# A graph layer on one core: two groups of PSUM copies moved behind the exponentials in ScalarE's queue

**Trace summary.** How to read it: one execution, slowest core, us unless ns; L and a number is a source line. 1 busy time by engine, 2 the same in 40 slices (tenths; PEclk the granted TensorE clock), 3 DMA queues, 4 the chain that set the end, 5 groups by cost and what they waited for, 6 DMA issues and landing times.

```text
span 359.6 us, 9058 instructions
## 1 busy us (share of the span) xinstructions
PE 329.1 (92%) x2631; PEld 239.1 (66%) x2638; DVE 229.0 (64%) x653; ACT 150.8 (42%) x468; POOL 122.0 (34%) x240
## 2 busy tenths in 40 slices
PE   0999999999999999999899999999999998999920
PEld 0577869996878888767455666566666664567810
DVE  4745767946350541847989776889876666567740
ACT  2355546404042150138043665445465665444610
POOL 8000000004000000715802555565555554454555
PEclk9999999999999999989999999999999999999985
DMA  6971415619999000000526599999999999998005
GB/s 176 297 153 41 129 43 128 170 59 341 387 387 347 1 0 2 1 0 0 195 99 234 206 390 387 384 386 385 387 362 389 386 385 386 386 387 324 6 6 66
DMA packets 52595, 79.09 MB, mean 220 GB/s; under 512 B 3447, under 2 KB 20035, under 8 KB 52548
## 3 DMA queue, kind: packets, MB, share of 16 engines
q1 hardware_dynamic: 51138, 77.09, 61.8%
q0 software_dynamic: 720, 0.64, 1.6%
q10 hardware_dynamic: 690, 0.77, 0.7%
HBM read 77.21 MB, written 1.30 MB: 218 GB/s over the span
## 4 chain that ended last, share of the span: by engine, by line
PE 87%; DVE 5%; issue 2%; POOL 2%; DMA 1%; POOLq 1%; ACT 1%; ACTq 0%; DVEq 0%
PE ps L1289 84%; PE ps L1292 3%; DVE reg L1282 1%; DMA reg<-in_x_dram 1%; POOL reg_w L596 1%; POOL out_dram L607 1%; POOLq L115 1%; DVE acc L850 1%; DVE cols L1151 0%; DVE reg L1145 0%; DVE colp L1157 0%; DVE acc L976 0%; ACTq L615 0%; DVE rank L1142 0%; DVE colp L1153 0%
## 5 line engine op out<-in xcount | busy, mean ns | idle before, releaser
L1289 PE MATMUL ps<-reg 128*64 128x256 f32 (+8 forms) x1444 | 224.7, 311 | 0.6 <-DVE reg L1145 0.2
L1289 PEld LDWEIGHTS ps<-reg 128*64 128x64 f32 (+5 forms) x1446 | 152.5, 142 | 13.1 <-issue 1.3
L1289 PE MATMUL ps<-reg,reg_w 128*64 (+1 forms) x688 | 156.8, 387 | 1.6 <-issue 1.6
L1289 PEld LDWEIGHTS ps<-reg,reg_w 128*64 128x64 f32 (+1 forms) x688 | 94.5, 140 | 51.8 <-issue 8.0
L596 POOL TENSOR_TENSOR reg_w<-reg_w 128x128 f32 x150 | 72.3, 482 | 82.9 <-ACT reg_w L821 74.6
L1237 DVE SCALAR_TENSOR_TENSOR reg_w<-reg_w,nid,reg 128x128 f32 x167 | 64.0, 387 | 33.4 <-PE ps L1289 31.2
L820 ACT COPY reg_w<-ps 64x128 f32<-64x128 f32 x150 | 39.4, 263 | 62.6 <-PE ps L1289 62.6
L1237 DVE SCALAR_TENSOR_TENSOR reg<-reg_w,reg 128x128 f32 x150 | 51.4, 343 | 0.2 <-issue 0.2
L821 ACT COPY reg_w<-ps 64x128 f32<-64x128 f32 x150 | 39.2, 261 | 3.6
L1065 DVE BATCH_NORM_STATS2 stats<-ps 128x6 f32<-128x256 f32 x15 | 6.5, 432 | 29.1 <-PE ps L1289 28.9
L1289 PE MATMUL ps<-reg_w,reg 128*128 128x256 f32 (+2 forms) x106 | 25.0, 367 | 0.0
(11 more groups left out here) (243 smaller groups left out, 283.4 us busy)
## 6 DMA issues: line engine op xcount, KB each, us to landing
reg<-in_L_ffn_w2s_dram SPq DMA_DIRECT2D x127, 512.0 KB, 11.5
reg<-in_edge_attr_dram SPq DMA_DIRECT2D x13, 336.0 KB
reg<-in_L_gnn_Wc_dram SPq DMA_DIRECT2D x3, 512.0 KB, 6.2
reg<-in_L_gnn_Wn_dram SPq DMA_DIRECT2D x3, 256.0 KB, 5.2
out_dram<-acc SPq DMA_DIRECT2D x1, 512.0 KB
reg<-in_edge_attr_dram SPq DMA_DIRECT2D x13, 39.0 KB
reg<-in_L_mix_w_qkv_dram ACTq DMA_DIRECT2D x1, 384.0 KB, 5.3
reg<-in_x_dram ACTq DMA_DIRECT2D x2, 128.0 KB, 2.8
```

Of the source, the lines that this page charges most:

```text
L1289: return e.matmul(to, lhsT, rhs, start=start, stop=stop, skip_group_check=True)
```

**Timings so far.**

- median of 3 runs: 361.56 us (361.46 to 363.37)
- the profiled execution: 361.46 us, span 359.6 us
- TensorE products busy: 329.1 us (92%)
- VectorE, ScalarE, GpSimd busy: 229.0, 150.8, 122.0 us
- mean granted TensorE clock: 0.979 of full speed
- chain that ended last: TensorE 87%, VectorE 5%, issue 2%
- edge products on TensorE in the chain: unbroken from 59.99 to 80.37 us

**Computes.**

```python
xn = _layernorm(x)
for i in range(3):                       # graph network, h = xn at first
    hn = h @ Wn[i] + bn[i]; et = e @ We[i] + be[i]
    s = segment_sum(hn[src] + et, dst); agg = s / max(cnt, 1)
    h = relu(layernorm(concat([hn, agg]) @ Wc[i] + bc[i], gamma[i], beta[i]))
# attention
q, k, v = split(rmsnorm(xn, g_pre) @ w_qkv)
q = softmax(q, over the 32 of a head) * SCALE
k = softmax(concat([mem_k, k]), over nodes)
out = rmsnorm((k @ v.T, applied to q) @ w_out + b_out, g_out) + xn
x = x + h + out
x = x + tree_ffn(layernorm(x))           # w1s (255 x 256), w2s (255 x 256 x 256)
```

**Modification.** In ScalarE's queue, `w12(1)` and `wn_T(2)` go from between the exponentials to behind `features(1)`. No instruction is added, removed or altered, and no other queue changes.

```diff
             raug(1)
             e.wait_ge(v_sub, 1)
             e.activation(qkv[:, :, 0:HID], qkv[:, :, 0:HID], ACT.Exp).then_inc(s_exp, 1)
-            w12(1)
             e.wait_ge(v_sub, 2)
             e.activation(small[0:MEM, 200:200 + HID], small[0:MEM, 200:200 + HID], ACT.Exp).then_inc(s_exp, 1)
-            wn_T(2)
             e.wait_ge(v_sub, 3)
             e.activation(qkv[:, :, HID:2 * HID], qkv[:, :, HID:2 * HID], ACT.Exp).then_inc(s_exp, 1)
             features(1)
+            w12(1)
+            wn_T(2)
             raug(2)
             features(2)
             w12(2)
```

**Estimate beforehand.** The prediction took TensorE, through its float32 products, to set the pace where the change acts. It added 2.0 us for the late w12(2) to 361.56 us, giving 363.6 us, range 362.7 to 364.5.

**Effect.** Change in run time: +0.58%.

The changed kernel takes 362.56 us (median of 20 runs, 360.99 to 365.25) against 360.90 us for the kernel before (median of 20 runs, 359.61 to 363.37). The ratio, which is nearer to that of the means (363.07 and 360.93 us) than to that of the medians, is 1.0058, with a 95% interval of 1.0037 to 1.0079: the change costs about 2.1 us (0.0058 x 360.9). The medians lie only 1.66 us apart, because the executions of the changed kernel fall into two groups, near 361.8 and 364.5 us. The ratios leave out two slow executions of the experiments, of 364.33 and 366.56 us, each over 1.5% above the fastest of its kernel. The profiled execution of the changed kernel took 363.66 us, with a span of 361.8 us.

The account below looks back on a forecast made before the run.

Parts of the forecast that it names:

- Which copy is waited for: At w12(2) on TensorE: it needs the third transposed Wn as weights, whose moved copy runs from 38.29 to 38.85 us.
- How long: At w12(2) on TensorE: start at 38.9 to 39.12 us instead of 36.98, so 1.9 to 2.15 us late.
- upper end: At w12(2): 2.15 us late, with 0.27 us between copy's end and product, as at TensorE's next wait for ScalarE-copied weights.
- Nothing gives it back: Behind w12(2): attention, z2_first, the edge products and the w2s stream all shift, so 2.0 us stays in the sum.
- The way out that it named: Attention stage: TensorE, waiting there for VectorE, closes half of the gap, about 362.5 us; chance of within 0.5%: 0.33.
- The level: Whole kernel: the starting time of 361.56 us, to which 2.0 us was added for 363.6 us.

**Why the prediction was right, and where it missed.**

The main cause is a wait of TensorE for one ScalarE copy. The third transposed Wn is the weights of w12(2), the eight products that multiply it by Wc. It was copied out of PSUM a microsecond before TensorE needed it; behind the exponential of the keys, the features and the two copies of W12 it comes so late that TensorE stands for 1.88 us, and w12(2) ends another 0.27 us later than this. With the wait filled with products of zeros, so that the clock didn't fall there, w12(2) ended 2.15 us late. Over all runs the change costs a factor of 1.0058 (1.0037 to 1.0079), 2.1 us. Lateness is counted in each trace from the last transpose of the keys, as the traces come there at different times.

- **Which copy is waited for: right.** The prediction named the transposed Wn, not the banks of W12. With that copy moved alone TensorE waited 0.91 us for it; with the features put behind it, 1.15 us; with both groups moved, 1.88 us.
- **How long: right in the sum, with some luck in its upper end.** It forecast that the copy ends at 38.85 us and that w12(2) starts 1.9 to 2.15 us late. In the trace the copy ended at 37.60 us, in an execution that was 1.21 us ahead, so at 38.81 on the old scale. The upper end added 0.27 us between the end of the copy and the product, read from another place. Here only 0.04 us passed between them. Another 0.27 us was there all the same, within w12(2): it took 3.72 us behind a wait against a share of 3.45 in an unbroken run, so that the lateness at its end is idle time plus 0.27 us in each full-clock trace: 0.91 gave 1.17, 1.15 gave 1.42, a wait of 1.43 put in without the change's order gave 1.70. That the two figures are equal is chance. Behind products of zeros that left no idle time w12(2) took 3.62 us, so most of this 0.27 us isn't a matter of the wait for the copy; what it consists of wasn't separated.
- **Nothing gives it back: right up to the last stage, open in it.** The lateness at the end of w12(2) and at the end of the edge products is the same: 3.84 and 3.84 us in the changed kernel, 1.70 and 1.69 with the inserted wait. At the start of the last stage it is still 3.79 us in the changed kernel (195.26 - 27.89 against 192.68 - 29.10). The way out that it named, that the attention stage closes half of the gap, didn't happen. The last stage, from the first copy of the tree's products (L820) to the end, was 0.4 us shorter in the changed kernel's trace, but over all eight traces it took 165.9 to 167.4 us, so that single traces can't show whether it gives something back.
- **The clock: missed.** The sum had only the wait, and took the granted clock as it was. In the trace of the changed kernel it fell to half behind the wait, and w12(2) took 5.41 us instead of 3.72, 1.69 us more. The prediction had no term for that and none for its opposite. One fall cost 1.5 to 1.7 us wherever it came: 1.69 in w12(2), 1.68 in the attention stage, 1.52 behind the edges (15.36 against 13.84), 1.63 around 156 us (97.74 against 96.11).
- **Why the total came out near the forecast all the same.** The profiled executions show how a mean clock reads: 0.983 is no fall (a stretch of 3 to 4 us at the lower clock) ahead of the tail, where TensorE has nothing left to do, 0.978 or 0.979 one, 0.973 or 0.974 two. Read so, with 0.976 to 0.980 as one fall, of 58 executions of the kernel before whose clock is on record 46 had one fall and 12 two, 1.21 on average. Of 47 of the changed kernel 15 had none, 9 one and 23 two, 1.17 on average. The falls spread wider, with medians of 361.8, 362.1 and 364.5 us, but are no more in number, so the average stays with the wait. That was luck: the forecast gave no reason for it. One trace alone would have put the cost at 3.84 us.
- **The level: 1 us off.** The forecast of 363.6 us stood on a median of three runs, 361.56; twenty have 360.90. So the measured median, 362.56 us, lies just under the stated range of 362.7 to 364.5, though the difference of 2.0 us was forecast well: the ratio gives 2.1, the medians 1.66.

The number of falls also explains much of the differences between the times and the traces. As an estimate, with 1.65 us taken off for each fall read from the mean clock, the mean of the changed kernel is 2.2 us over that of the kernel before (2.15 in the filled trace), that of the kernel with only the transposed Wn's copy moved 1.1 (1.17), and that of the kernel with the inserted wait 1.9 (1.70). It fits the others less well: 2.2 us for the delay filled with products (1.93), 2.6 for the changed kernel with its wait filled (2.15) and 0.6 with the features behind the moved copies (1.42).

What decides in which execution the clock falls stays open. A delay of the same size filled with products (5 of 12 executions with two falls) and one spent standing (5 of 12) can't be told apart. The medians by number of falls aren't 1.65 us apart either, so the start of an execution may play a part that wasn't separated.

**What to carry to other kernels.**

When a copy moves down a queue, write down when its reader starts and when the copy ends now: here the slack was 1.05 us (36.98 - 35.93) and the copy ended 2.88 us later (38.81 - 35.93), which leaves 1.83 us; TensorE waited 1.88. On an engine that works almost without a gap such a wait is handed on: here it stood in full at the end of the edge products, some 40 us later. Before a trace is read as the cost of a change, set the granted clock of both executions side by side, for a fall that comes in some executions can make one trace show nearly twice the cost (3.84 us here, against 2.1 in the times).

**What the runs showed of the hardware.**

- TensorE's granted clock fell to half behind 1.88 us of standing in both traces of the changed kernel (0.66 and 0.50 in the windows from 38 to 42 us of the first), but not behind 0.91, 1.15 or 1.43 us in one trace each. With the wait filled it fell some 8 us later, in the attention stage behind products with a single column, which in the kernel before ran without a fall. So these traces don't show that the standing alone decides. The Trainium skill, "TensorE: Matmul & The Clock Gate", the section on HAM oscillation, describes a kernel in which DMA waits between groups of matmuls, longer than this one, bring the clock down, so that the next group runs at the lower clock. The trace of the changed kernel shows the same order of events, and the next group was charged 1.69 us.
- The same page of the Trainium skill, in Part 1, says of the warm-up at a kernel's start that it varies from run to run of one kernel. In this case falls in the middle of a kernel vary too: by the mean clock the changed kernel's 47 executions had none, one or two in 15, 9 and 23 cases.
- With the work delayed by 1.9 us and TensorE kept busy, 7 of 12 executions had no fall ahead of the tail, going by the mean clock, though no execution of the kernel before (0 of 58) was without one; in the trace of one of the seven the fall around 156 us is gone. Where the clock falls depends on timing some 120 us upstream of the place.
- w12(2) took 3.72 us behind a wait, 3.62 us behind products of zeros without a wait, and 3.45 us by its share of an unbroken run (5.18 x 16/24).
